# A written order for the last two units, and the FFN projections of unit 14 behind the last output projection

**Profile.** How to read it: one execution, slowest core, us unless ns; L and a number is a source line. 1 busy time by engine, 2 the same in 40 slices (tenths; PEclk the granted TensorE clock), 3 DMA queues, 4 the chain that set the end, 5 groups by cost and what they waited for, 6 DMA issues and landing times.

```text
span 717.0 us, 17119 instructions
## 1 busy us (share of the span) xinstructions
PE 648.1 (90%) x5545; PEld 300.3 (42%) x5545; DVE 534.0 (74%) x2443; ACT 500.7 (70%) x1074; POOL 456.7 (64%) x850
## 2 busy tenths in 40 slices
PE   7898998989899999989898998989899798989985
PEld 2323344444454444444353443434344343444343
DVE  4398787969789797959688695977869588686412
ACT  2247877887878787777776776767777577776820
POOL 7055647585747668685958769586786948645421
PEclk9959999999999999999998999989999899999999
DMA  7532414142231414333132423304332322410200
GB/s 216 155 111 57 140 34 132 47 126 56 63 99 47 133 46 134 76 113 76 47 112 76 135 68 110 85 27 134 76 114 74 96 73 65 133 48 25 79 27 15
DMA packets 52440, 62.38 MB, mean 87 GB/s; under 512 B 5120, under 2 KB 38784, under 8 KB 52224
## 3 DMA queue, kind: packets, MB, share of 16 engines
q1 hardware_dynamic: 52352, 61.30, 28.7%
HBM read 29.03 MB, written 27.26 MB: 79 GB/s over the span
## 4 chain that ended last, share of the span: by engine, by line
PE 51%; POOL 18%; DVE 10%; ACT 7%; issue 7%; SPq 4%; DMA 2%; POOLq 0%; ACTq 0%; DVEq 0%
PE pv L412 13%; PE p L380 9%; PE p L396 5%; DVE spill L723 5%; PE shared L492 5%; POOL xn L983 4%; PE shared L440 3%; PE shared L484 3%; SPq L308 3%; POOL qk_rot L999 3%; POOL qk_rest L995 3%; POOL probs L950 3%; PE shared L460 3%; POOL rstd L962 2%; DMA aug<-nmax_t 2%
## 5 line engine op out<-in xcount | busy, mean ns | idle before, releaser
L723 DVE CUSTOM_DVE_ANT_0 spill<-p,causal 128x128 bf16<-128x128 f32 (+3 forms) x1024 | 439.3, 486 | 123.4 <-PE p L380 121.9
L572 ACT ACTIVATE probs<-p 128x512 f32<-128x512 f32 (+2 forms) x768 | 363.5, 528 | 63.2 <-PE p L396 57.5
L380 PE MATMUL p<-aug 61*128 61x128 bf16 (+3 forms) x1024 | 226.3, 313 | 19.8 <-DVE rmax L723 19.1
L396 PE MATMUL p<-aug 64*128 64x512 bf16 (+3 forms) x1024 | 220.5, 310 | 5.4 <-DMA aug<-nmax_t 3.3
L950 POOL TENSOR_SCALAR_AFFINE_SELECT probs<-probs 128x512 f32<-128x512 f32 x256 | 163.4, 651 | 72.1 <-ACT probs L572 71.8
L412 PE MATMUL pv<-probs,v_aug 128*32 128x512 f32 (+3 forms) x2048 | 195.5, 455 | 0.0
L380 PEld LDWEIGHTS p<-aug 61*128 61x128 bf16 x1024 | 69.4, 95 | 177.7 <-DVE rmax L723 113.9
L723 DVE DVE_READ_ACCUMULATOR2_ANT rmax<- 128x1 f32 x1024 | 84.9, 83 | 0.0
L396 PEld LDWEIGHTS p<-aug 64*128 64x128 bf16 x1024 | 71.3, 95 | 28.6 <-ACT probs L572 10.9
L412 PEld LDWEIGHTS pv<-probs,v_aug 128*32 128x32 f32 x2048 | 40.9, 109 | 53.2 <-issue 35.8
L924 POOL CAST nmax_p<-rmax 128x16 bf16<-128x16 f32 x64 | 13.6, 212 | 68.1 <-DVE rmax L723 67.6
(11 more groups left out here) (77 smaller groups left out, 689.3 us busy)
## 6 DMA issues: line engine op xcount, KB each, us to landing
aug<-terms SPq DMA_DIRECT2D x128, 192.0 KB, 3.3
terms<-parts SPq DMA_DIRECT2D x32, 384.0 KB, 2.8
terms<-parts SPq DMA_DIRECT2D x32, 256.0 KB, 3.1
terms<-parts SPq DMA_DIRECT2D x32, 128.0 KB, 2.8
aug<-nmax_t SPq DMA_DIRECT2D x256, 3.0 KB
qk_sw<-qk SPq DMA_DIRECT2D x16, 256.0 KB, 3.7
x_sb<-in_x SPq DMA_DIRECT2D x7, 256.0 KB, 7.1
out<-x_sb SPq DMA_DIRECT2D x7, 256.0 KB, 3.2
```

Of the source, the lines that this page charges most:

```text
L380: last = pe.matmul(out[:, n_, :], aug[row:row + MAX_ROW, 0, pair, qt * P:(qt + 1) * P], aug[row:row + MAX_ROW, 1, pair, 0:length], start=T ...
L396: last = pe.matmul(p2[:, i % RING, m * width:(m + 1) * width], aug[row:row + HALF, 1, pair, kt * P:(kt + 1) * P], aug[row:row + HALF, 0, p ...
L572: act.activation(dst, src, ACT.Exp).then_inc(exp_done, 1)
L723: last = dve.tensor_tensor_reduce(out=spill[:, g % 2, GH * P * (qt * (qt + 1) // 2) + j * length:GH * P * (qt * (qt + 1) // 2) + (j + 1) * ...
```

**Starting point.**

| | us |
|---|---|
| median of 3 runs (lowest, highest) | 718.79 (718.43, 720.82) |
| the profiled execution's own time | 718.79 |
| its span in the profile | 717.0 |
| TensorE busy | 648.1 (90%) |
| VectorE busy | 534.0 (74%) |
| ScalarE busy | 500.7 (70%) |
| GpSimd busy | 456.7 (64%) |

**Task.**

```python
def _L0_attn_a_ref(x, WQ, WK, WV, WO):
    Q = jnp.einsum('bsd,hkd->bhsk', x, WQ)
    K = jnp.einsum('bsd,hkd->bhsk', x, WK)
    V = jnp.einsum('bsd,hkd->bhsk', x, WV)
    scores = jnp.einsum('bhqd,bhkd->bhqk', Q, K) / math.sqrt(d_k)
    scores = jnp.where(causal, scores, -jnp.inf)
    probs = jax.nn.softmax(scores, axis=-1)
    attn = jnp.einsum('bhqk,bhkv->bhqv', probs, V)
    return jnp.einsum('bhsv,hdv->bsd', attn, WO)
...
def _L0_ffn_ref(x, W_r, W_k, W_v, mu_r, mu_k):
    x_prev = jnp.concatenate([jnp.zeros((B, 1, C), x.dtype), x[:, :-1, :]], axis=1)
    xr = mu_r * x + (1.0 - mu_r) * x_prev
    xk = mu_k * x + (1.0 - mu_k) * x_prev
    r = jax.nn.sigmoid(jnp.einsum('btc,dc->btd', xr, W_r))
    k = jnp.einsum('btc,dc->btd', xk, W_k)
    k_act = jnp.square(jax.nn.relu(k))
    out = r * jnp.einsum('btc,dc->btd', k_act, W_v)
...
x = L0_attn_a_x          # (8, 512, 128) float32, 16 heads of 8
x = x + _L0_attn_a_ref(_layernorm(x, axis=-1), WQ, WK, WV, WO)
x = x + _L0_ffn_ref(_layernorm(x, axis=-1), W_r, W_k, W_v, mu_r, mu_k)
x = x + _L0_attn_b_ref(_layernorm(x, axis=-1), W_q, W_k, W_v, W_o)
x = x + _L0_ffn_ref(_layernorm(x, axis=-1), W_r, W_k, W_v, mu_r, mu_k)
```

**Change tried.** The loop over bodies ends with unit 15's pass 1, and each engine gets a list, `finish`, for what is left. In it fk, fr and fv of unit 14 stand behind oproj of unit 15. The shared rounds behind the last pass 1 may use two banks of `p1` beside `shared` (the last number in `TAIL`; 0 is `shared`). Unit 15 has its own middle result, `x_last`. For the last two groups of unit 15, ScalarE issues two of the four transfers of the maxima. The places and numbers of the warming matmuls change. Where the code below read or wrote `shared`, it now takes `room(...)`; the lists of ScalarE and GpSimd keep the old order of exponentials and masks.

```diff
+TAIL = [
+    (UNITS - 1, "max_t", 3, 0),
+    (UNITS - 2, "attn_t", 0, 0),
+    (UNITS - 2, "oproj", 0, 0),
+    (UNITS - 2, "fx_t", 0, 0),
+    (UNITS - 1, "onat", 0, 0),
+    (UNITS - 1, "onat", 1, 1),
+    (UNITS - 1, "attn_t", 0, 2),
+    (UNITS - 1, "oproj", 0, 0),
+    (UNITS - 2, "fk", 0, 1),
+    (UNITS - 2, "fr", 0, 2),
+    (UNITS - 2, "fv", 0, 1),
+    (UNITS - 1, "fx_t", 0, 0),
+    (UNITS - 1, "fk", 0, 2),
+    (UNITS - 1, "fr", 0, 0),
+    (UNITS - 1, "fv", 0, 2),
+]
...
+        x_last = sb("x_last", [P, SEQ])
...
+        in_order = [(u + dv, name, k, 0) for u in range(FIRST_BODY, UNITS) for s in range(SLOTS)
+                    for _, name, dv, k in ROUNDS[s] if active(u + dv)] + TAIL
+
+        def room(v, name, k=0):
+
+            at = [r[:3] for r in in_order].index((v, name, k))
+            n = in_order[at][3]
+            return p1[:, n, :] if n else shared[:, :]
+
+        def mid(v):
+
+            return x_last if v == UNITS - 1 else x_mid
+
+        def late(v, g):
+
+            return v == UNITS - 1 and g >= 2
+
+        def bank_before(v, name, k):
+
+            at = [r[:3] for r in in_order].index((v, name, k))
+            for w, n, part, bank in reversed(in_order[:at]):
+                if bank == in_order[at][3]:
+                    return taken[n], w * PER_UNIT[n] + (part + 1)
+            return (p1_max, UNITS * GROUPS * P1_UNITS) if in_order[at][3] else None
 
         def run(eng, body):
 
...
                     row = HALF * par + MAX_ROW
+                    if par and late(v, g):
+                        break
...
+            def finish():
+                put_max(UNITS - 1, 3)
...
-                if u < 0:
-                    keep_warm(3)
-                if u > UNITS or u == UNITS and s >= 2:
-                    pe.wait_ge(p1_max, UNITS * GROUPS * P1_UNITS)
-                    keep_warm(3)
...
+            def finish():
+                pass2(UNITS - 1, 2, 0)
+                pass2(UNITS - 1, 2, 1)
+                times_v(UNITS - 1, 1, 0)
+                pass2(UNITS - 1, 2, 2)
+                pass2(UNITS - 1, 2, 3)
+                pass2(UNITS - 1, 2, 4)
+                times_v(UNITS - 1, 1, 1)
+                shared_round(UNITS - 1, "max_t", 3)
+                pass2(UNITS - 1, 2, 5)
+                pass2(UNITS - 1, 2, 6)
+                times_v(UNITS - 1, 1, 2)
+                pass2(UNITS - 1, 2, 7)
+                pass2(UNITS - 1, 2, 8)
+                shared_round(UNITS - 2, "attn_t", 0)
+                pass2(UNITS - 1, 2, 9)
+                times_v(UNITS - 1, 1, 3)
+                pass2(UNITS - 1, 2, 10)
+                shared_round(UNITS - 2, "oproj", 0)
+                pass2(UNITS - 1, 2, 11)
+                pass2(UNITS - 1, 3, 0)
+                pass2(UNITS - 1, 3, 1)
+                times_v(UNITS - 1, 2, 0)
+                pass2(UNITS - 1, 3, 2)
+                pass2(UNITS - 1, 3, 3)
+                pass2(UNITS - 1, 3, 4)
+                times_v(UNITS - 1, 2, 1)
+                pass2(UNITS - 1, 3, 5)
+                pass2(UNITS - 1, 3, 6)
+                times_v(UNITS - 1, 2, 2)
+                pass2(UNITS - 1, 3, 7)
+                pass2(UNITS - 1, 3, 8)
+                pass2(UNITS - 1, 3, 9)
+                times_v(UNITS - 1, 2, 3)
+                pass2(UNITS - 1, 3, 10)
+                pass2(UNITS - 1, 3, 11)
+                times_v(UNITS - 1, 3, 0)
+                shared_round(UNITS - 2, "fx_t", 0)
+                times_v(UNITS - 1, 3, 1)
+                times_v(UNITS - 1, 3, 2)
+                times_v(UNITS - 1, 3, 3)
+                shared_round(UNITS - 1, "onat", 0)
+                shared_round(UNITS - 1, "onat", 1)
+                keep_warm(2)
+                shared_round(UNITS - 1, "attn_t", 0)
+                keep_warm(2)
+                shared_round(UNITS - 1, "oproj", 0)
+                shared_round(UNITS - 2, "fk", 0)
+                shared_round(UNITS - 2, "fr", 0)
+                shared_round(UNITS - 2, "fv", 0)
+                keep_warm(4)
+                shared_round(UNITS - 1, "fx_t", 0)
+                keep_warm(2)
+                shared_round(UNITS - 1, "fk", 0)
+                shared_round(UNITS - 1, "fr", 0)
+                shared_round(UNITS - 1, "fv", 0)
...
+                    act.copy(nmax_t[:, :], src.bitcast(BF16)[0:4 * PARTS, 0:SEQ]).then_inc(taken[name], 1)
+                    if late(v, k):
+                        act.wait_ge(taken[name], v * 4 + (k + 1))
+                        for jj in range(2):
+                            act.dma_start(aug[HALF + MAX_ROW:2 * HALF, 0, 2 * k + jj, :],
+                                          nmax_t[6 + 3 * jj:6 + 3 * jj + PARTS, :]).then_inc(max_in[k], 16)
...
+                take(UNITS - 1, "max_t", 3)
...
+                exps(UNITS - 1, 3, 11)
+                take(UNITS - 2, "fx_t", 0)
+                out_copy(UNITS - 1, 3)
+                take(UNITS - 1, "attn_t", 0)
+                take(UNITS - 2, "fk", 0)
+                take(UNITS - 2, "fr", 0)
+                take(UNITS - 1, "fx_t", 0)
+                take(UNITS - 1, "fk", 0)
+                take(UNITS - 1, "fr", 0)
+
...
-                dve.tensor_tensor(x_mid[:, :], shared[:, :], x_at(v), ALU.add).then_inc(taken["oproj"], 1)
+                if v < UNITS - 1:
+                    dve.wait_ge(x_ready, due(dve, v + BATCH))
+                dve.tensor_tensor(mid(v)[:, :], room(v, "oproj"), x_at(v), ALU.add).then_inc(taken["oproj"], 1)
 
...
+            def finish():
+                add_attn(UNITS - 2)
+                stats(UNITS - 2, 1, x_mid, 0)
+                stats(UNITS - 2, 1, x_mid, 1)
+                stats(UNITS - 2, 1, x_mid, 2)
+                stats(UNITS - 2, 1, x_mid, 3)
+                mean_var(UNITS - 2, 1)
+                normalise(UNITS - 2, 1, x_mid, 0)
+                normalise(UNITS - 2, 1, x_mid, 1)
+                normalise(UNITS - 2, 1, x_mid, 2)
+                normalise(UNITS - 2, 1, x_mid, 3)
+                divide(UNITS - 1, 0)
+                divide(UNITS - 1, 1)
+                add_attn(UNITS - 1)
+                stats(UNITS - 1, 1, x_last, 0)
+                stats(UNITS - 1, 1, x_last, 1)
+                stats(UNITS - 1, 1, x_last, 2)
+                stats(UNITS - 1, 1, x_last, 3)
+                mean_var(UNITS - 1, 1)
+                normalise(UNITS - 1, 1, x_last, 0)
+                normalise(UNITS - 1, 1, x_last, 1)
+                normalise(UNITS - 1, 1, x_last, 2)
+                normalise(UNITS - 1, 1, x_last, 3)
+                use_gate(UNITS - 2)
+                use_gate(UNITS - 1)
+
...
+            def finish():
+                split_max(UNITS - 1, 3)
+                mask(UNITS - 1, 1, 2)
+                mask(UNITS - 1, 1, 3)
+                mask(UNITS - 1, 2, 0)
+                mask(UNITS - 1, 2, 1)
+                mask(UNITS - 1, 2, 2)
+                mask(UNITS - 1, 2, 3)
+                inv_std(UNITS - 2, 1)
+                normalise_rows(UNITS - 2, 1, 0)
+                normalise_rows(UNITS - 2, 1, 1)
+                normalise_rows(UNITS - 2, 1, 2)
+                normalise_rows(UNITS - 2, 1, 3)
+                mask(UNITS - 1, 3, 0)
+                mask(UNITS - 1, 3, 1)
+                mask(UNITS - 1, 3, 2)
+                mask(UNITS - 1, 3, 3)
+                square(UNITS - 2)
+                inv_std(UNITS - 1, 1)
+                normalise_rows(UNITS - 1, 1, 0)
+                normalise_rows(UNITS - 1, 1, 1)
+                normalise_rows(UNITS - 1, 1, 2)
+                normalise_rows(UNITS - 1, 1, 3)
+                add_ffn(UNITS - 2)
+                square(UNITS - 1)
+                add_ffn(UNITS - 1)
+
```

More of the change, by code:

```diff
@@ L59 @@
 ]
+TAIL = [
[15 more added lines that the diff above has]
+]
 PER_UNIT = {"attn_t": 1, "max_t": 4, "oproj": 1, "xn_t": 1, "qproj": 1, "kproj": 1, "fx_t": 1, "fk": 1,
             "fr": 1, "onat": NAT, "fv": 1, "vproj": 1}
-FIRST_BODY, LAST_BODY = -3, UNITS + 1
+FIRST_BODY = -3
 def active(v):
@@ L221, in rope_table @@
             return rope[:, k * 2 * SEQ + first:k * 2 * SEQ + first + n]
[L223 to L236, removed]
+        in_order = [(u + dv, name, k, 0) for u in range(FIRST_BODY, UNITS) for s in range(SLOTS)
[14 more added lines that the diff above has]
+            return (p1_max, UNITS * GROUPS * P1_UNITS) if in_order[at][3] else None
         def run(eng, body):
-            for u in range(FIRST_BODY, LAST_BODY + 1):
+            for u in range(FIRST_BODY, UNITS):
                 body(u)
@@ L325, in body @@
                 swap(u + 2)
+            def finish():
+                put_max(UNITS - 1, 3)
             run(sp, body)
+            finish()
             orr = out_d.rearrange("b (t p) d -> b p t d", p=P)
@@ L420, in tile_t, with shared_round @@
                 return slice(i * P, (i + 1) * P)
-            def shared_round(u, s, step, name, dv, k):
-                v = u + dv
+            def shared_round(v, name, k):
```

(98 more changed lines are left out.)

**Outcome.** Run time went down by 0.63%.

| | before | after |
|---|---|---|
| median (lowest, highest), us | 718.79 (718.43, 720.82) | 715.09 (713.99, 715.55) |
| runs | 5 | 5 |
| the profiled execution's own time | 718.79 | 715.55 |
| its span in the profile | 717.0 | 713.8 |

The ratio of the times is 0.9937, with a 95% interval of 0.9924 to 0.9949: the changed kernel is 3.7 us faster by the medians, 4.5 us by the ratio. The forecast was 7.5 us and 711.3 us, so the direction and about half of the size were right. The ratio, put on the time before, gives 714.3 us, just at the upper end of the forecast range of 708.8 to 714.3 us; the median of 715.09 us lies 0.8 us above it.

What follows compares the result with a forecast made beforehand. Behind the last pass 1, TensorE's program and a chain through one PSUM bank set the end. 5.5 + 0.75 + 0.65 + 0.8 + 0.3 + 1.1 - 1.6 = 7.5 us: 718.8 becomes 711.3 us, range 708.8 to 714.3.

Steps and rivals of the forecast that it cites:

- The end of the weighted sums: Unit 15's last weighted sums, without unit 14's fk, fr, fv and two warming groups ahead: 5.5 us gained.
- two queues would start pass 2 two issues of 0.64 us earlier: Splitting the maxima transfers over two queues starts pass 2 of unit 15's last groups about 1.3 us earlier.
- ScalarE might pay up to 1.3 us for the last group: ScalarE's queue may lose up to 1.3 us to the two transfers it now issues for the last group.
- The second transpose of the weighted sums (onat) under the first division: Behind the weighted sums, two banks let the second onat run under the first division: 0.75 us gained.
- The square of unit 14 ahead of the reciprocal root of unit 15: GpSimd does unit 14's square (1.04 us) before unit 15's inv_std, behind the last oproj: 1.6 us lost.
- fk, fr and fv themselves fit under the normalisation: Behind the last oproj, unit 14's moved projections (5.1 us) fit under the normalisation.
- Fr without its wait for k_relu: In the late chain, fr needn't wait for k_relu: 0.65 us gained.
- fv without its wait for the gate: In the late chain, fv needn't wait for the gate: 0.8 us gained.
- one warming matmul less: In the late chain, two warming matmuls instead of three: 0.3 us gained.
- the clock: Fk of unit 15 took 3.06 us at granted clock 0.57; with TensorE busy before it, 1.1 us comes back.
- The strongest way to the other side: TensorE at half clock after the weighted sums: moved projections take 10 us, total about 721 us; slower had chance 0.03.

**Why the prediction was right in direction and twice too large.**

The change made the kernel 3.7 us faster by the medians, 4.5 us by the ratio of 0.9937. The main cause of the gain is that fk, fr and fv of unit 14 no longer stand in front of unit 15's last weighted sums: with them put back there, and all else as changed, the kernel took 720.93 us, 0.1% above the kernel before. The two further banks matter too: without them, and with the projections moved, it took 718.87 us, 0.1% below the kernel before. The main cause of the missing half is that ScalarE, which computes the exponentials that TensorE waits for, now issues two of the four transfers of the maxima in each of the last two groups: with SyncE issuing all of them, the changed kernel took 709.41 us, 1.4% below the kernel before.

Term by term, by the chain of waits from the copy of the maxima of unit 15's third group on:

- **The end of the weighted sums, forecast 5.5 us earlier, was 2.7 us earlier** (27.46 us behind that copy before, 24.75 after). This is the term that was mis-sized. The forecast put the last weighted sums near 686 us, behind the last masks, 6.1 us earlier than before, and took 5.5; it reasoned that two queues would start pass 2 two issues of 0.64 us earlier and that ScalarE might pay up to 1.3 us for the last group, and entered neither in the sum. The end at the last masks was right: behind the normalised rows of unit 14 the sums ended 3.77 us later, where they had taken 10.47.

  The runs show that the second queue cost 4.0 us: the stretch is 20.77 us long with SyncE alone. The saving hardly existed, since on the chain the transfers from SyncE ended a wait of TensorE of only 0.42 us. And by the semaphore updates in the traces the last transfer of the third group landed 3.87 us behind the start of the copy with two queues and 4.36 us behind it with SyncE alone: 0.5 us sooner and not 1.3, since ScalarE's own first issue took 1.49 us. ScalarE is the engine that pass 2 waits for, and while it issued (1.49 and 0.67 us for the third group, 0.70 and 0.76 for the fourth) no exponentials ran. The third group was left out of the forecast altogether.

  TensorE's weight loads waited 1.48 us for the exponentials (its matmuls 1.19), and then its granted clock was 0.84 and 0.59 in two stretches of 3 us, against 1.00 with SyncE alone: two matmuls of pass 2 and eight of the weighted sums took 0.79 and 1.86 us, where they take 0.39 and 0.99 us at 1.00, so about 1.3 us of the 4.0 are the slower clock. All four profiles in which ScalarE issued have this fall, and the two in which it didn't have a clock of 1.00 there. Put alone into the kernel before, the two queues made it 4.4 us slower (724.26 us, ratio 1.0061). Without the second queue the term would have been 6.7 us, more than forecast: 5.0 us of projections and 1.3 us of warming matmuls went, and the rest of the work closed up.

  The Trainium skill ("DMA: Bandwidth & Descriptors", section "Issuing engines are not separate DMA queues") says that initiating transfers on several engines "will only save the time on the sequencer it takes to initiate the DMA". The traces agree in that two issues of 0.64 us left SyncE's queue, and show the other side: the same two issues then cost 1.46 to 2.16 us of the engine that computes.
- **The second transpose of the weighted sums (onat) under the first division, forecast 0.75 us, gave 0.92** up to the end of the last output projection (6.54 to 5.62 us). Right: with one bank the stretch was 6.61 us again.
- **The square of unit 14 ahead of the reciprocal root of unit 15, forecast 1.6 us lost, cost 1.31** (4.80 to 6.11 us). Right: with the FFN of unit 14 put back, which takes this square out of the way, the stretch was 4.81 us again. That fk, fr and fv themselves fit under the normalisation was right too, but only with the further banks: with one bank the stretch was 8.56 us.
- **Fr without its wait for k_relu, fv without its wait for the gate, one warming matmul less and the clock, forecast 2.85 us, gave 3.07** (9.69 to 6.62 us). Right, and piece by piece: from the transposes of fx to fk of unit 15 1.73 us became 1.41, fk itself 3.06 became 2.00, and from its end to fv 3.63 became 1.91. The part of the clock is seen in the move's absence: with the projections put back, TensorE had no matmul in a stretch of 3 us behind the output projection, the granted clock then read 0.50, and fk of unit 15 took 3.68 us instead of 2.00.

The terms measured, -2.71 - 0.92 + 1.31 - 3.07 + 0.03 for the last stretch, are -5.36 us. The profiled pair differs by only 3.2 us in span, since the profile after came to that copy 2.16 us later; that offset was absent or present in other profiles too, and nothing ties it to the change.

The strongest way to the other side, a fall to half the clock behind the weighted sums, didn't come: the clock was 1.00 from 676 us to the end of the last matmul. It fell in another place, ahead of them, where ScalarE held TensorE up.

The move and the banks each bring a part. With the second queue in all of them, the kernel took 724.26 us with neither, 720.93 us with the banks, the written lists and the fewer warming matmuls but without the move, 718.87 us with the move on one bank, and 715.09 us with both (this one from the series before). By the times the parts alone bring 3.3 and 5.4 us of the 9.2; by the stretches 3.4 and 4.2 of 9.5, so some of the gain needs both. Either part alone did little more than pay for the second queue, since the kernel before was at 719.58 us in the same series. How the 3.3 us without the move divide among the banks, the warming matmuls and unit 15's own middle result was not tried one by one.

**What to carry to other kernels.**

Before a transfer's issue is given to a second engine to shorten a chain, read what that engine is doing: each issue stands in its program like an instruction (here 0.67 to 1.49 us of ScalarE), and if it feeds the engine that sets the pace, its time is on the path, while the transfer may have ended only a short wait. When independent work is moved off the critical stretch into a gap, check that it fits the gap in every resource it holds: a PSUM bank shared with the chain makes the moved work wait for the chain, and the chain for it, and an engine with a fixed order (GpSimd here, with the square) puts it in front of what is urgent. Compare profiles from a common event shortly ahead of the change, not from the start of the span, when runs of the same code reach that event at different times.

**What the runs showed of the hardware.**

- An issue of the same kind of transfer (3 KB, SBUF to SBUF) took 0.64 us on SyncE's queue (the median of 252 in the changed kernel, at most 0.83); on ScalarE's queue the first took 1.49 us, the next three 0.67, 0.70 and 0.76. The first took 1.48 or 1.49 us in all four profiles in which ScalarE issued. Why it is longer wasn't tried.
- The start of the kernel has two lengths that nothing in the code explains: the third copy of row maxima began between 57.56 and 57.63 us in two profiles and between 59.75 and 60.14 us in the other four. Up to the third copy of unit 15 they then all took between 606.5 and 607.1 us. Ahead of the third copy of a run TensorE's granted clock was near 0.50 for 14 to 20 us. It was so for about 20 us in three of the four late profiles, and for 14 to 17 us in the fourth and in the two early ones, so the low clock alone doesn't account for the two lengths. What sets either wasn't tried.
